# Halves of the key range in place of thirds: the running maximum of an attention kernel, and one PSUM bank for its value sums

### Which function is being tuned?

```python
x = x + xattn(layernorm(x), ctx, ctx, length)     # x 2048 x 256, ctx 1601 x 256, cut into 16 heads of 64
x = x + moe_ffn(layernorm(x))                     # 8 experts, top 2
# inside xattn, for each head:
scores = einsum('bhqd,bhkd->bhqk', rope(q), rope(k)) / sqrt(64)
scores = where(arange(1601) < length, scores, -inf)
attn   = softmax(scores)
out    = einsum('bhqk,bhkd->bhqd', attn, v)
```

### What was edited?

With 10 key tiles a query tile's 1280 keys were cut into three parts of 427, one PSUM bank and one reduction each, in a ring of three slots. They are now cut into two halves of 640. A half is two matmuls of 320 columns in two banks, and one VectorE reduction over both. The ring has two slots of two banks, four banks in all. To make room, the tile of value sums `pv` goes from two banks, used in turn by block, to one; the first product with the values in a block waits for the copy of the last block's sums rather than for that of the block before it. A block has 8 reductions in place of 12, and 16 matmuls in place of 12.

```diff
-        if kt * P <= 3 * 512:
-            self.width = -(-kt * P // 3)
-            self.parts = [[min(j * self.width, kt * P - self.width)] for j in range(3)]
-            self.part_slots = 3
-        else:
-            self.width = -(-L // 4)
-            self.parts = [[2 * h * self.width, (2 * h + 1) * self.width] for h in range(2)]
-            self.part_slots = 1
+        self.width = kt * P // 4
+        self.parts = [[2 * h * self.width, (2 * h + 1) * self.width] for h in range(2)]
+        self.part_slots = 2
...
-        part_max = sb("part_max", [P, 2, QT, 3])
+        part_max = sb("part_max", [P, 2, QT, 2])
...
-        pv = pb("pv", [P, 2, 512])
-        mx = pb("mx", [P, 3, 512])
+        pv = pb("pv", [P, 512])
+        mx = pb("mx", [P, 4, 512])
...
-                                out = pv[:, i % 2, qt * (HD + 1):(qt + 1) * (HD + 1)]
+                                out = pv[:, qt * (HD + 1):(qt + 1) * (HD + 1)]
...
-                        act.activation(o_raw[:, i % 2, :, :].rearrange("p t v -> p (t v)"), pv[:, i % 2, 0:QT * (HD + 1)],
+                        act.activation(o_raw[:, i % 2, :, :].rearrange("p t v -> p (t v)"), pv[:, 0:QT * (HD + 1)],
...
-                    act.sem_inc(o_copied, 2)
+                    act.sem_inc(o_copied, 1)
...
-                        need(dve, o_copied, p, BLOCKS, i + 1 + 2)
+                        need(dve, o_copied, p, BLOCKS, i + 1 + 1)
```

### What does the profiler show before the change?

One profiled execution on the slowest core, in us unless ns is written; L12 is line 12 of the kernel. 1 busy time (PEld: TensorE's weight loads), 2 busy tenths in 40 slices (PEclk: granted clock), 3 DMA queues, 4 the chain that ended last, 5 costly groups with the idle time before them and its releaser, 6 DMA issues. The chain is left out here.

```text
span 1287.5 us, 32960 instructions
## 1 busy us (share of the span) xinstructions
PE 1082.7 (84%) x12820; PEld 714.4 (55%) x13006; DVE 1006.2 (78%) x1829; ACT 674.9 (52%) x1297; POOL 663.7 (52%) x465
## 2 busy tenths in 40 slices
PE   1546989989988998998998899899959853999996
PEld 0332556556656655655665665566649741666663
DVE  5736999899899999989989999999935753555553
ACT  3523555655565565565555556555535541455553
POOL 1053683584476468368457647834459235233232
PEclk9866999999999999999999999999979875999998
DMA  7033232432423233243242333316635413333331
GB/s 263 5 73 89 78 86 52 121 85 61 110 79 89 72 94 84 52 125 85 57 112 77 88 77 92 78 40 211 228 116 187 139 63 94 46 53 52 56 54 14
DMA packets 103969, 117.04 MB, mean 91 GB/s; under 512 B 47293, under 2 KB 86014, under 8 KB 102526
## 3 DMA queue, kind: packets, MB, share of 16 engines
q1 hardware_dynamic: 91406, 100.46, 28.2%
q0 software_dynamic: 7152, 8.43, 3.9%
q10 hardware_dynamic: 5248, 5.92, 1.6%
HBM read 39.46 MB, written 36.87 MB: 59 GB/s over the span
## 5 line engine op out<-in xcount | busy, mean ns | idle before, releaser
L841 DVE TENSOR_REDUCE part_max<-mx 128x1 f32<-128x427 f32 x768 | 420.2, 593 | 56.0 <-PE mx L621 54.8
L746 ACT ACTIVATE prob<-sc 128x512 f32<-128x512 f32 x640 | 347.7, 595 | 186.7 <-PE sc L609 182.9
L941 POOL TENSOR_TENSOR prob_lo<-prob 128x1024 bf16<-128x1024 f32 x128 | 249.3, 1948 | 255.9 <-ACT prob L746 255.9
L650 PE MATMUL pv<-VV,prob_lo 128*128 128x65 bf16 x2560 | 269.6, 195 | 0.0
L648 PE MATMUL pv<-VV,prob 128*128 128x65 bf16 x2560 | 268.4, 193 | 0.8 <-POOL prob_lo L941 0.6
L649 PE MATMUL pv<-VV,prob 128*128 128x64 bf16 x2560 | 268.5, 193 | 0.0
L853 DVE TENSOR_TENSOR prob_lo<-prob 128x1024 bf16<-128x1024 f32 x192 | 261.3, 1361 | 6.3 <-ACT prob L746 6.3
L621 PE MATMUL mx<-K,Q 128*128 128x427 bf16 x768 | 238.4, 350 | 27.9 <-DVE part_max L841 17.3
L648 PEld LDWEIGHTS pv<-VV,prob 128*128 128x128 bf16 x2560 | 240.5, 99 | 31.7 <-POOL prob_lo L941 0.7
L649 PEld LDWEIGHTS pv<-VV,prob 128*128 128x128 bf16 x2560 | 237.8, 97 | 27.2
L609 PE MATMUL sc<-Q,K 65*128 65x512 bf16 x640 | 243.8, 381 | 10.4 <-issue 4.0
(11 more groups left out here) (180 smaller groups left out, 1498.3 us busy)
## 6 DMA issues: line engine op xcount, KB each, us to landing
expert_inputs<-zeros SPq DMA_DIRECT2D x129, 129.0 KB, 2.8
Q<-we SPq DMA_DIRECT2D x48, 256.0 KB, 4.0
we<-in_w_exp SPq DMA_DIRECT2D x8, 1536.0 KB, 8.2
q32s<-q SPq DMA_DIRECT2D x128, 64.0 KB, 2.0
attention_out<-o_out SPq DMA_DIRECT2D x64, 128.0 KB, 2.0
o_in<-attention_out SPq DMA_DIRECT2D x16, 512.0 KB, 4.1
K<-we SPq DMA_DIRECT2D x48, 160.0 KB, 3.4
VV<-next_v SPq DMA_DIRECT2D x16, 322.5 KB, 3.7
```

Of the source, the lines that this page charges most:

```text
L650: ins = pe.matmul(out, prob_lo[:, s % PRING, j, qt * P:(qt + 1) * P], VV[a][:, t, HD:VW], start=False, stop=t == pl.kt - 1, skip_group_che ...
L746: act.activation(prob[:, s % PRING, j, :], sc[n % 2][:], ACT.Exp, scale=HD ** -0.5).then_inc(exp_done, 1)
L841: dve.tensor_reduce(part_max[:, b_ % 2, qt, h:h + 1], mx[:, pl.part_banks(qt, h)[0]:pl.part_banks(qt, h)[-1] + 1, 0:pl.width], mybir.AxisL ...
L941: pool.tensor_tensor(prob_lo[:, s % PRING, 0:g, :], prob[:, s % PRING, 0:g, :], hi_half(prob[:, s % PRING, 0:g, :])[:, :, 1::2], ALU.subtr ...
```

### How long did it take before?

| | |
|---|---|
| median of 3 runs | 1280.08 us (1278.47 to 1281.13) |
| the profiled execution: its own time | 1289.36 us |
| the profiled execution: span | 1287.5 us |
| attention's parts, first and last start in the span | 103.2 and 935.4 us |
| busy in five stretches of 100 us within attention, mean | PE 91.66%, DVE 93.53%, ACT 57.98%, POOL 60.42% |
| granted TensorE clock in each of those stretches | 1.00 |
| instructions at L841, and at L621 | 768 and 768, each 128 x 427 |

### Did it help?

The kernel now needs 3.1% more time.

The changed kernel takes 1319.47 us, the median of 4 runs (1317.63 to 1322.48), against 1280.61 us before. The ratio is 1.0307, with a 95% interval of 1.0279 to 1.0334: 39 us slower, where 14 us faster was forecast. The profiled execution took 1317.63 us, its span 1315.7 us.

The account below looks back on a forecast made before the run. VectorE was taken to bound attention: 18 to 26 us saved on reductions, less about 6 us of added waits, gave a net gain of 12 to 20 us, a little lost to the ring; 1266 us, range 1254 to 1279.

Parts of the forecast that it names:

- only a little of the gain is lost to the coarser ring: In attention, the coarser ring of two slots was to take a little of the net gain of 12 to 20 us.
- VectorE is the bound, so that the end moves by about what VectorE gains: In attention, VectorE was taken as the fuller engine, nine tenths busy or close, TensorE a little behind; its gain passes through.
- the 12 to 20 us: Forecast net gain in attention: VectorE's saving of 18 to 26 us less about 6 us of added waits.
- four reductions fewer in a block save 18 to 26 us of VectorE's reductions: In 64 attention blocks, eight halves take 5.9 to 6.1 us against 6.2 to 6.6, saving 18 to 26 us.
- the next block's first half reaches VectorE 0.09 us later, 6 us in all: After each row of maxima VectorE waits for two matmuls instead of one: about 0.09 us a block, 6 us.
- the single bank of value sums costs little: At the copy of the value sums: little cost, since ScalarE copies at once and TensorE has other work first.
- the way to the other side: TensorE waits 0.2 us more at two places a block for halves; with the bank, about 1287 us; chance of slower 0.12.

### Why was the prediction wrong?

The kernel became 39 us slower where a gain of 14 us was forecast. The main cause, shown: the shorter ring moved a wait of TensorE to a bad place. A block of 512 queries is walked in five slots, 0 to 4, to which the parts of the scores are dealt; TensorE may write a part when the one that held its place in the ring has been read. With three places of a third each, the first part in slot 0 needed the last third of slot 3, which VectorE reads before the rotary work that it does for the next pair of heads. With two places of a half each it needs the first half of slot 4, which VectorE reads after that work. In four blocks of a pair TensorE then stood idle for 0.7 to 2.0 us, and the scores of the slot, which come next in its program, and with them ScalarE's exponentials, stood behind it. With one half dealt to slot 0 instead of slot 4, and nothing else altered, the changed kernel took 1284.86 us in place of 1319.47; with the scores put ahead of the parts, and the deal left alone, 1284.92 us. With one third moved from slot 3 to slot 4 in the kernel before, which makes the same stall without halves, it rose from 1280.36 to 1307.77 us. The way to this is what the Trainium skill, page "Perfetto Trace Analysis", section "Optimization Strategy", advises: find the gaps on the engine, then the instruction whose semaphore update ends each, and make that dependency start sooner or complete faster. The runs agree: one part dealt to another slot gave back 35 us.

The sum: added up over six pairs of the timeline, TensorE's waits for the ring grew from 2.4 to 5.2 us a pair, and the clock (below) cost an estimated 1.6 us more, together 4.4 of the 5.5 us that a pair became longer. Of the rest, TensorE's wait for VectorE ahead of the projection of the values grew by 0.8 us a pair, and its wait for the joined maxima shrank by 0.5. The second block of a pair, 0.7 us longer, holds no wait for the ring; its loss is not explained.

Step by step:

- That only a little of the gain is lost to the coarser ring: this step failed, and it turned the sign. The wait for the ring at this one place, with what stood behind it, cost about 35 of the 39 us: they came back when one half was dealt to another slot and the ring left as it was.
- That VectorE is the bound, so that the end moves by about what VectorE gains: this step failed too, and with it the 12 to 20 us. To begin with, VectorE gained nothing in sum: its reductions took 16 us less, its `turned` instructions 17 us more, and its busy time went from 1006.2 to 1012.7 us. Without the stall it did gain: with one half dealt to another slot it was busy 988.8 us, and still the kernel was not faster than before. VectorE was busy 93.53% and TensorE 91.66% of five stretches of 100 us in attention, and the two wait on each other. The second figure is a little low besides: the page of the kernel before counts 495 of one of the two score matmuls and 640 of the other, though they are issued in pairs, so 145 records are missing.

```profile
L609 PE MATMUL sc<-Q,K 65*128 65x512 bf16 x640 | 243.8, 381 | 10.4 <-issue 4.0
...
L608 PE MATMUL sc<-Q,K 128*128 128x512 bf16 x495 | 188.4, 381 | 0.6 <-ACT prob L746 0.6
```

  The gaps that they leave are counted as idle time before the next matmul, 10.4 us in all, so they hide at most 1.2% of the 832 us of attention: TensorE was some 93% busy, about as full as VectorE. With 15 us taken off the reductions of the kernel before by reading 407 of 427 columns, it came down by 5.6 us; with 82 us taken off, by reading 320, by 14.8 us. In the last pair's blocks, where nothing is projected ahead, the reason is plain: over 900 to 950 us of the changed kernel TensorE is busy throughout, and a block there takes 10.86 us against 10.94 before. With 320 columns read in the kernel before, the same block takes 10.85 us. The stretch of the changed kernel (columns: window and its length, busy us of PE, PEld, DVE, ACT, POOL, then clock and DMA):

```profile
900.00:950.00 50.00, 50.00 (x739) 34.85 (x739) 45.40 (x61) 29.62 (x56) 21.34 (x15) 1.00 0.54 165
```

- That four reductions fewer in a block save 18 to 26 us of VectorE's reductions: a little too high. The group's busy time fell from 420.2 to 404.1 us, 16 us; a half took 404.1 / 512 = 0.79 us where 0.74 to 0.77 was estimated.
- That the next block's first half reaches VectorE 0.09 us later, 6 us in all: not separated from VectorE's other waits for the parts, which went from 40.8 to 53.0 us in 750.
- That the single bank of value sums costs little: right. With it alone the kernel before took 1280.71 us, a ratio of 1.0004 (0.9993 to 1.0014).
- That the way to the other side is a longer wait for the ring, 0.2 us at two places in a block, together with the single bank, 1287 us: the wait for the ring was the right mechanism, at the wrong size and without its place, and the bank had no part in it. The 0.2 us are about what one reduction got longer (815 ns against 593). What counts is what else VectorE has in its program ahead of the read that frees the place: TensorE waited up to 1.95 us at one place, with the scores queued behind.

Two more things belong to the account. The longest of the four stalls is long because VectorE itself is held there. A `key` of one element per partition took 1.79 us, from 510.86, and ended when GpSimd's 1.90 us product, begun at 510.75, ended. The Trainium skill, page "SBUF — State Buffer", section "Who interferes with whom", says that a VectorE instruction with two SBUF inputs contends with a GpSimd instruction that reads SBUF, and that the port pair they share is an exclusive lock. The trace agrees: this `key` has two SBUF inputs, and the same instruction takes 0.16 us at 79.23, where it begins between two GpSimd instructions; the reductions, which read only PSUM, stay between 0.794 and 0.828 us in all 512 instances. The kernel before has a `key` of 1.73 us in the same block, but there TensorE had its scores made when it came to wait, for 0.87 us. That `turned`, also with two SBUF inputs, got longer for the same reason is likely but was not tried.

The other is TensorE's clock. Right behind the longest stall the granted clock fell to the lower level, 1.2 GHz, for most of 3.6 us (mean 0.55); TensorE had been idle for 1.95 us just before, and was busy throughout the stretch. Three stretches of the changed kernel (columns: window and its length, busy us of PE, PEld, DVE, ACT, POOL, then clock and DMA):

```profile
508.00:514.40 6.40, 4.31 (x65) 3.07 (x64) 6.31 (x8) 2.21 (x5) 4.46 (x3) 1.00 0.23 69
514.40:518.00 3.60, 3.60 (x33) 2.40 (x32) 3.42 (x4) 1.55 (x3) 1.00 (x1) 0.55 0.02 5
518.00:524.00 6.00, 5.65 (x76) 3.75 (x73) 4.44 (x8) 4.08 (x8) 5.52 (x6) 0.99 0.23 71
```

That costs an estimated 3.6 x 0.45, about 1.6 us. Such a stretch comes eight times in attention (twice in the first pair, once in each of the next six), so it is at most some 13 of the 39 us, as a consequence of the stall. The kernel of thirds with one part moved keeps a clock of 1.00 around its stall and lost 27 us; that fits, but the clock was not tried by itself.

What stays open: halves without the stall were still 4.5 us slower than the kernel before, where a like saving on the reductions alone was worth 5.6 us. The 10 us between may be the coarser ring (waits of 1.07 us remain in such blocks) or the longer slot 0; they were not separated. The moved half has a price of its own: in the first block of a pair, where nothing is projected, a block takes 11.24 us with it, against 10.87 in the kernel before and 10.80 in the changed one, and TensorE waits 0.27 us for the ring there. The four more matmuls in a block cost nothing that can be seen in the last pair, where TensorE is full (10.86 us against 10.94).

### What carries over to other kernels?

A ring's depth is to be read in the consumer's program, not in elements: for each write find the read that frees its place, what the consumer does ahead of that read, and what the producer has queued behind the write; where the wait must stay, put the work that others need ahead of it. When two engines are about equally full, a saving on one of them is not to be summed through to the end: look for how long the other waits for it (here some 6 us in a pair of 107) and expect less than that. Look at the whole engine's busy time, too, and not only at the group that was made cheaper. And count an engine's instructions before comparing busy shares, since records can be missing; here they hid about 1% of TensorE's busy share.

### What did the runs show of the hardware?

A reduction from PSUM went by its length, in one bank or over two: 480 ns for 320 columns, 572 for 407, 592 for 427 (medians, one bank), and 815 ns for 640 columns over two banks. That is 1.05 ns a column from 427 to 640, close to the 1.05 between 320 and 427, so crossing a bank cost nothing that can be seen. A VectorE instruction on one element per partition took 1.79 us while GpSimd worked, and 0.16 us elsewhere in the same trace: a small instruction can be the longest link between two reads.
